# Selective scan, feed-forward and eight experts on one core: decay factors in PSUM, one buffer slot per state, C spread by TensorE, a GpSimd sum for chunk 1

**Profiler page.** One profiled execution on the slowest core, in us unless ns is written; L12 is line 12 of the kernel. 1 busy time (PEld: TensorE's weight loads), 2 busy tenths in 40 slices (PEclk: granted clock), 3 DMA queues, 4 the chain that ended last, 5 costly groups with the idle time before them and its releaser, 6 DMA issues.

```text
span 209.7 us, 2563 instructions; the slowest of 8 cores (203.0 to 209.7 us)
## 1 busy us (share of the span) xinstructions
PE 155.9 (74%) x846; PEld 127.2 (61%) x846; DVE 159.8 (76%) x211; ACT 83.8 (40%) x157; POOL 109.9 (52%) x77
## 2 busy tenths in 40 slices
PE   7470995657519993956784956579798999999990
PEld 5350872223213782853662944549597999999990
DVE  2489599999997679999999999965527666554533
ACT  5110999609997004221310211604143644445520
POOL 1257679999760199966986683943808010000001
PEclk9997698888996999799558896968888888888887
DMA  5960299896392011318950000000000000000000
GB/s 67 283 209 0 38 205 277 263 237 174 80 224 98 0 21 32 100 15 177 159 104 0 0 0 0 0 0 0 3 0 0 0 5 25 0 3 2 0 3 25
DMA packets 12946, 14.82 MB, mean 71 GB/s; under 512 B 1373, under 2 KB 7557, under 8 KB 12933
## 3 DMA queue, kind: packets, MB, share of 16 engines
q1 hardware_dynamic: 12501, 14.04, 28.1%
q10 hardware_dynamic: 432, 0.61, 1.3%
HBM read 14.33 MB, written 0.33 MB: 70 GB/s over the span
## 4 chain that ended last, share of the span: by engine, by line
issue 36%; DVE 32%; PE 12%; POOL 9%; DMA 6%; ACT 3%; DVEq 1%; POOLq 0%; ACTq 0%
DVE h L812 9%; DVE hc L836 8%; DMA b_rep<-bc_dram 5%; DVE xn L758 3%; POOL w L1046 3%; DVE hc L855 3%; POOL w_lo L1071 3%; POOL rstd L1033 2%; PE ps_m L497 2%; DVE hm L928 2%; DVE hc L851 1%; DVE w_hi L909 1%; DVE diag_d L961 1%; ACT dA L631 1%; PE ps_c L450 1%
## 5 line engine op out<-in xcount | busy, mean ns | idle before, releaser
L812 DVE TENSOR_TENSOR_SCAN h<-dA,w 128x512 f32<-128x512 f32 x32 | 58.3, 1849 | 0.1
L1046 POOL TENSOR_TENSOR w<-u,b_rep 128x512 f32<-128x512 f32 x31 | 55.1, 1806 | 4.7 <-DMA b_rep<-bc_dram 2.0
L673 ACT ACTIVATE sg<-ps_g 128x512 f32<-128x512 f32 x32 | 19.2, 599 | 58.9 <-PE ps_g L469 51.0
L1033 POOL TENSOR_TENSOR rstd<-ve,minus_half 128x2 f32<-128x2 f32 x8 | 6.4, 804 | 67.9 <-DVE ve L753 67.8
L928 DVE TENSOR_TENSOR hm<-sg,ps_u 128x512 f32<-128x512 f32 x32 | 21.8, 681 | 22.8 <-PE ps_u L469 15.6
L631 ACT ACTIVATE dA<-dt,a_neg 128x255 f32<-128x255 f32 x64 | 26.1, 494 | 14.3 <-DVE h L812 14.3
L412 PE MATMUL ps_y<-hc,ident 128*128 128x512 f32 x32 | 20.2, 772 | 14.6 <-DVE hc L836 14.6
L465 PE MATMUL ps_g<-x_hi,w_lo 128*128 128x256 f32 x64 | 24.2, 377 | 6.8 <-DVE hm L928 6.8
L1071 POOL TENSOR_TENSOR w_lo<-w_stage,w_hi 128x1024 fp32r<-128x1024 f32 x8 | 21.9, 2753 | 5.3 <-DVE w_hi L909 3.7
L465 PEld LDWEIGHTS ps_g<-x_hi,w_lo 128*128 128x128 f32 x64 | 14.7, 230 | 10.1 <-issue 9.8
L412 PEld LDWEIGHTS ps_y<-hc,ident 128*128 128x128 f32 x32 | 6.7, 228 | 22.9 <-DVE hc L836 20.0
(11 more groups left out here) (154 smaller groups left out, 330.8 us busy)
## 6 DMA issues: line engine op xcount, KB each, us to landing
b_rep<-bc_dram SPq DMA_DIRECT2D x15, 256.0 KB, 6.7
w_stage<-wg SPq DMA_DIRECT2D x8, 256.0 KB, 7.7
w_stage<-wu SPq DMA_DIRECT2D x8, 256.0 KB, 8.5
w_down<-wd SPq DMA_DIRECT2D x8, 256.0 KB, 6.7
c_rep<-bc_dram SPq DMA_DIRECT2D x8, 256.0 KB, 6.4
hc<-conv_rows ACTq DMA_DIRECT2D x1, 512.0 KB, 7.6
w_sb<-w SPq DMA_DIRECT2D x2, 256.0 KB, 9.0
xf<-x SPq DMA_DIRECT2D x2, 128.0 KB, 5.6
```

Of the source, the lines that this page charges most:

```text
L673: fn(sg[:, p % 2, :], ps_g[p % 2][:, :], ACT.Silu).then_inc(silu_ready, 1)
L812: nc.vector.tensor_tensor_scan(h[:, g % H_RING, :], dA[:, g % DA_RING, :, :].rearrange("p t l -> p (t l)"), w[:, g % W_RING, :], 0.0, ALU. ...
L1046: tt(both(w[:, g % W_RING, :]), both(u[:, c, :]), twice(b_rep[:, q % B_RING, tile(n % 2)]), ALU.mult).then_inc(w_ready, 1)
```

**Timings so far.**

| what | value |
|---|---|
| time, median of 3 runs | 212.46 us (212.32 to 212.69) |
| span of the profiled execution, slowest core | 209.7 us |
| TensorE matmul / VectorE / GpSimd / ScalarE busy | 155.9 / 159.8 / 109.9 / 83.8 us |
| chain that ended last | issue 36%, VectorE 32%, TensorE 12%, GpSimd 9%, DMA 6%, ScalarE 3% |
| VectorE busy, 40 slices, tenths | 2489599999997679999999999965527666554533 |
| TensorE busy, 40 slices, tenths | 7470995657519993956784956579798999999990 |

**Task.**

```python
x = x0 + x0 + mamba(layernorm(x0))          # the block's residual, and one around it
x = layernorm(x + ffn(layernorm(x)))        # relu feed-forward, 128 -> 512 -> 128
for wg, wu, wd in experts:                  # 8 experts, all applied to every position
    acc += (silu(x @ wg) * (x @ wu)) @ wd
out = layernorm(x + acc)
# inside mamba, for each channel d (256) and state n (16), over positions t:
h[d, n] = exp(dt[t, d] * A[d, n]) * h[d, n] + dt[t, d] * B[t, n] * xc[t, d]
y[t, d] = sum_n h[d, n] * C[t, n];  y = (y + D * xc) * silu(z)
```

**Patch.** The decay factors are written into PSUM, a ring of four banks for chunk 0 and of two for chunk 1; for chunk 1, states 2 to 15 are first made in SBUF and copied to PSUM later (`aside`, `bring`). w, state and product of one state share one slot of a ring of eight, each overwriting the one before. C of chunk 1 is spread over the partitions by TensorE into PSUM, as C of chunk 0 was, instead of by a broadcast DMA. The sum of chunk 1 over its states is a chain of additions into one tile, of which GpSimd does 14 and VectorE the last two; D*xc is put into that tile first by ScalarE. The expert pairs use three PSUM banks in rotation instead of four. Other steps move: `diag_d`, relu and the turned copies of chunk 0 from VectorE to ScalarE, casts of two weight tiles from VectorE to ScalarE, B's second pair of states from DMA to TensorE and ScalarE, the row of the convolution weights from a 512 KB broadcast DMA to a small one spread by TensorE. All order tables are written anew.

```diff
-    DA_RING, W_RING, H_RING, HC_RING, STAGE_RING, B_RING, C_RING = 14, 6, 3, 4, 3, 4, 4
+    SLOTS, STAGE_RING, B_RING = 8, 3, 4
...
-        ps_g = [bank("ps_g0"), bank("ps_g1")]
-        ps_u = [bank("ps_u0"), bank("ps_u1")]
...
+        ps_d = [bank(f"ps_d{k}") for k in range(4)]
+        ps_c = [bank("ps_c0"), bank("ps_c1")]
...
+        ps_e = [ps_c[1], ps_d[2], ps_d[3]]
...
+        def gate_bank(g):
+            return ps_e[2 * g % 3]
+        def up_bank(g):
+            return ps_e[(2 * g + 1) % 3]
+        def decay(g):
+            return ps_d[g % 4] if g < NS else ps_d[g % 2]
...
+            def aside(n):
+                exps(NS + n, dA[:, n - DIRECT, :, :], dA_stored)
+            def bring(n):
+                act.wait_ge(dA_stored, n - DIRECT + 1)
+                act.wait_ge(zeroed, 4)
+                act.wait_ge(scanned, steps(NS + n - 2))
+                fn(decay(NS + n)[:, :], dA[:, n - DIRECT, :, :].rearrange("p t l -> p (t l)"), ACT.Copy).then_inc(dA_ready, 1)
...
-                nc.vector.tensor_tensor_scan(h[:, g % H_RING, :], dA[:, g % DA_RING, :, :].rearrange("p t l -> p (t l)"),
-                                             w[:, g % W_RING, :], 0.0, ALU.mult, ALU.add).then_inc(scanned, 1)
+                nc.vector.tensor_tensor_scan(slot(g)[:, at], decay(g)[:, at], slot(g)[:, at], 0.0,
+                                             ALU.mult, ALU.add).then_inc(scanned, 1)
...
-                    c_pair = c_rep[:, q % C_RING, :]
+                    tt(both(slot(g)), both(slot(g)), twice(bank[:, tile(n % 2)]), ALU.mult).then_inc(read_out, 1)
...
-                tt(both(w[:, g % W_RING, :]), both(u[:, c, :]), twice(b_rep[:, q % B_RING, tile(n % 2)]),
-                   ALU.mult).then_inc(w_ready, 1)
+                tt(both(slot(g)), both(u[:, c, :]), twice(b_rep[:, q % B_RING, tile(g % 2)]), ALU.mult).then_inc(w_ready, 1)
...
-            def add(r, first, s):
+            def add(n):
+                if n == 0:
+                    pool.wait_ge(dx_ready, 1)
+                else:
+                    pool.wait_ge(chained, n)
+                pool.wait_ge(read_out, steps(NS + n))
+                tt(chain[:, :], chain[:, :], slot(NS + n), ALU.add).then_inc(chained, 1)
```

More of the change, by code:

```diff
@@ L235, in split_turn, with steps, slot, c_bank @@
             return (e - SPLITS.start // 2) % NE
-        def slot(c, n):
-            return hc[:, (n + c * (n // 4)) % HC_RING, :]
+        def steps(g):
+            return g + 1 + (g >= NS - 1)
+        def slot(g):
+            return slots[:, g % SLOTS, :]
+        def gate_bank(g):
+            return ps_e[2 * g % 3]
+        def up_bank(g):
+            return ps_e[(2 * g + 1) % 3]
+        def c_bank(q):
+            if q < NQ:
+                return ps_c[q % 2]
+            return ps_y if q in (NQ + 2, NQ + 4, NQ + 6) else ps_c[0]
+        def decay(g):
+            return ps_d[g % 4] if g < NS else ps_d[g % 2]
         def since(eng, s, value):
@@ L300, in _ @@
                 load_expert(e)
[L301 to L319, removed]
+            for name, numbers in placed(SP_AT, 0, 99):
+                if name == "expert":
+                    load_expert(*numbers)
+                if name == "down":
+                    load_down(*numbers)
+                if name == "store_bc":
+                    store_bc(*numbers)
+                if name == "b":
+                    load_b(*divmod(numbers[0], NQ))
+                if name == "tail_weights":
+                    sp.dma_start(wout_sb[:, :, :], wout.rearrange("(t p) n -> p t n", p=P)).then_inc(tailw_loaded, DMA)
+                    sp.dma_start(w1_sb[:, :], w1).then_inc(tailw_loaded, DMA)
+                    sp.dma_start(w2_sb[:, :, :], w2.rearrange("(k p) n -> p k n", p=P)).then_inc(tailw_loaded, DMA)
             for c in range(NCH):
@@ L341, in turn1, with conv @@
+            def turn1(c, dst):
                 pe.wait_ge(ln_done[0], c + 1)
                 pe.wait_ge(ident_made, 1)
-                turn(0, c, ps_g[c], xn[:, c, :, :].rearrange("p j d -> p (j d)"))
-            def conv(c, t):
-                if t == 0:
-                    pe.wait_ge(xnT_ready, c + 1)
-                since(pe, xc_ready, NT * (c - 1) + t + 1)
+                if c == 1:
+                    pe.wait_ge(xnT_ready, 1)
+                turn(0, dst, flat(xn[:, c, :, :]))
+            def conv(c, t, dst):
+                pe.wait_ge(xnT_ready, c + 1)
+                if c == 1 and t == 0:
+                    pe.wait_ge(w_first, 1)
+                    pe.wait_ge(b_copied[0], 1)
@@ L350, in conv @@
                 for k in range(TAPS):
-                    pe.wait_ge(wconv_made, k + 1)
-                    last = mm(ps_u[t][:, 0:L], wconv[:, k, blk(t)], xnT[:, c, k:k + L],
-                              start=(k == 0), stop=(k == TAPS - 1))
+                    since(pe, wconv_made, k + 1 if c == 0 and t == 0 else 0)
+                    last = mm(dst, wconv[:, k, blk(t)], xnT[:, c, k:k + L], start=(k == 0), stop=(k == TAPS - 1))
                 last.then_inc(conv_done, 1)
             def z(c):
-                pe.wait_ge(xnT_ready, c + 1)
@@ L366, in x_proj, with dt_proj @@
                 pe.wait_ge(xproj_loaded, DMA)
-                since(pe, bc_ready, c)
+                since(pe, sz_ready, NCH * c)
                 for t in range(NT):
-                    last = mm(ps_m[0:XP, 0:L], xproj_sb[:, t, :], xc[:, c, tile(t)], start=(t == 0), stop=(t == NT - 1))
+                    pe.wait_ge(xc_ready, NT * c + t + 1)
+                    last = mm(dst[0:XP, 0:L], xproj_sb[:, t, :], xc[:, c, tile(t)], start=(t == 0), stop=(t == NT - 1))
                 last.then_inc(xproj_done, 1)
-            def dt_proj(c):
+            def dt_proj(c, dst):
@@ L387, in spread, with sum_y @@
                 last.then_inc(s, 1)
-            def spread_b():
-                pe.wait_ge(bc_ready, 1)
-                spread(ps_b, 0, 0, b_spread)
             def spread_c(q):
-                pe.wait_ge(bc_ready, 1)
+                c = q // NQ
                 if q == 1:
-                    pe.wait_ge(w_first, 1)
-                since(pe, read_out, 2 * (q - 1))
-                spread(ps_cs[q % 2], 0, NS + 2 * q, c_spread)
-            def sum_y(q):
-                if q == 0:
+                    pe.wait_ge(bc_rows, 1)
+                before = 1 if q == NQ + 1 else 2
+                if q == NQ + 2:
+                    pe.wait_ge(ln_done[2], 1)
+                elif q >= before:
+                    pe.wait_ge(read_out, steps(2 * (q - before) + 1))
+                if c:
+                    pe.wait_ge(bc_ready, 2)
+                spread(c_bank(q), c, NS + 2 * (q % NQ), c_spread)
+            def sum_y(n):
+                if n == 0:
                     pe.wait_ge(dt_ready, NT)
@@ L421, in add_in @@
-            def add_in(a, dst):
-                for j in range(NJ):
-                    mm(dst[:, blk(j)], ident[:, :], a[:, j, :], start=(j == 0), stop=False)
-            def out_proj(c, dst):
-                if c == 0:
-                    add_in(xf[:, c, :, :], dst)
-                pe.wait_ge(y2_ready, c + 1)
-                pe.wait_ge(tailw_loaded, 3 * DMA)
-                for j in range(NJ):
-                    for t in range(NT):
+                if n < NS - 1:
+                    pe.wait_ge(read_out, steps(n))
+                    mm(ps_y[:, :], ident[:, :], slot(n), start=False, stop=False).then_inc(y_summed, 1)
+                else:
+                    for t in range(NT):
+                        pe.wait_ge(read_out, n + t + 1)
+                        mm(ps_y[:, tile(t)], ident[:, :], slot(n)[:, tile(t)], start=False, stop=t == 1).then_inc(y_summed, 1)
@@ L433, in out_proj, with add_in @@
+            def add_in(a, dst, first):
+                for j in range(NJ):
+                    mm(dst[:, blk(j)], ident[:, :], a[:, j, :], start=(first and j == 0), stop=False)
+            def out_proj(c, dst, done=True):
+                for t in range(NT):
+                    pe.wait_ge(y2_ready, NT * c + t + 1)
+                    for j in range(NJ):
                         last = mm(dst[:, blk(j)], y2[:, t * L + j * P:t * L + (j + 1) * P], wout_sb[:, t, :],
-                                  start=(c == 1 and j == 0 and t == 0), stop=(j == NJ - 1 and t == NT - 1))
@@ L435, in out_proj @@
-                last.then_inc(out_done, 1)
+                                  start=(c == 1 and j == 0 and t == 0), stop=(done and j == NJ - 1 and t == NT - 1))
+                if done:
+                    last.then_inc(out_done, 1)
             def turn23(k, c, dst):
                 pe.wait_ge(ln_done[k], c + 1)
-                turn(k, c, dst, xn[:, c, :, :].rearrange("p j d -> p (j d)"))
+                turn(k, dst, flat(xn[:, c, :, :]))
             def ffn1(c, f, dst):
-                if f == 0:
-                    pe.wait_ge(hT_ready, c + 1)
+                pe.wait_ge(hT_ready, c + 1)
@@ L444, in ffn1 @@
```

(330 more changed lines are left out.)

402 lines of the change are left out of this document (140 added, 262 removed), and 37 rows, old and new, of tables (ACT_AT, DVE_AT, PE_AT, POOL_AT).

**Predicted.** VectorE was taken to bound the kernel from first scan to tenth expert pair, 26.1 to 137.7 us. Savings of 3 before chunk 0, 7 in it and 22 after make 32 of 212.5 us: about 180 us, range 171 to 190.

**After the run.** Change in run time: -21.2%.

| | before | after |
|---|---|---|
| time, median | 212.57 us (212.32 to 212.69, 4 runs) | 167.37 us (166.94 to 167.77, 4 runs) |
| ratio of the two | | 0.788 (95% interval 0.786 to 0.791) |
| span of the profiled execution, slowest core | 209.7 us | 165.4 us |
| VectorE / GpSimd busy | 159.8 / 109.9 us | 118.2 / 96.3 us |
| ScalarE / TensorE matmul busy | 83.8 / 155.9 us | 96.8 / 138.7 us |

What follows compares the result with a forecast made beforehand.

Steps and rivals of the forecast that it cites:

- The rival: Scans stay at 1.85 us beside GpSimd, whose chain grows to 14 additions, 13 us more; about 219 us; slower given chance 0.05.
- The 219 us: Whole kernel's end time if scans stay at 1.85 us and GpSimd's longer chain holds up the last states and pairs.
- Ahead of the first scan: Before chunk 0: diagonals and casts that leave VectorE save about 3 us.
- Chunk 0: From 26.1 to 66.5 us: 16 times 1.92 us, with ScalarE waits 33 us against 40.4, so 7 saved.
- Chunk 1, 22 us: Between 66.5 and 137.7 us: scans, products, additions and steps to ScalarE save 22 us, net of TensorE and GpSimd-chain waits.
- the 72 us behind the tenth pair stay: After the tenth expert pair at 137.7 us: the remaining 72 us were forecast unchanged.
- Three banks instead of four: Expert pairs: should cost little, since a pair waits for the product two pairs earlier as before.

**Why the prediction was right in direction and too small.**

**What was right.** The forecast read from before that a scan and a product with C are slow because both their inputs lie in SBUF while GpSimd works, and that one operand in PSUM would free them; it put a scan at about 1.25 us, a product at 0.67 and a GpSimd product below 1.8. Measured: 1.21, 0.67 and 1.29. The main cause of the gain is this: with the decays and C of chunk 1 put back into SBUF, and all else as after, the kernel took 203.7 us against 167.4, so 36.3 of the 45.2 us (212.57 less 167.37) come from the place of these two operands. With the decays alone put back it lost 28.6 us, with C alone 5.4. That it is GpSimd and not the memory was shown for the scans with the decays left in SBUF and GpSimd's products cut to a thirty-second of their columns: six scans in succession, beside an idle GpSimd, took 1.2 us each. The trace of before shows it for scans and for products with C; VectorE and, below it, GpSimd:

```profile
62.99 2.33 DVE L812 TENSOR_TENSOR_SCAN h<-dA,w 128x512 f32<-128x512 f32 x2
...
98.58 0.66 DVE L836 TENSOR_TENSOR hc<-h,c_rep 128x512 f32<-128x512 f32 x1
```

```profile
71.02 0.70 POOL L1033 TENSOR_TENSOR rstd<-ve,minus_half 128x2 f32<-128x2 f32 x1 [10.21 <-DVE ve L753]
...
80.88 1.54 POOL L1033 TENSOR_TENSOR rstd<-ve,minus_half 128x2 f32<-128x2 f32 x1
...
99.32 2.12 POOL L1053 TENSOR_TENSOR hc<-hc 128x512 f32<-128x512 f32 x1 [1.74 <-DVE hc L836]
```

GpSimd is idle for 10.21 us up to 71.02 and for 1.74 us up to 99.32. In the first gap two scans from SBUF take 2.33 us, in the second a product with C from SBUF takes 0.66. One row was misread: the scan of 1.21 us at 80.72 was called alone, but GpSimd started a small instruction beside it at 80.88, and that took 1.54 us in place of 0.70. There GpSimd was the one held up.

The Trainium skill, page "SBUF — State Buffer", section "Who interferes with whom", says that an instruction of VectorE with at most one input in SBUF does not contend with GpSimd (outside the two-port modes), and that one with two does, against a GpSimd instruction that reads SBUF. This case's traces agree: 1.21 us for the scan with one input in SBUF beside a busy GpSimd, 2.0 with two.

**The rival.** That a scan would stay at 1.85 us because it still reads and writes its slot in SBUF, and that the longer GpSimd chain would then end the kernel at 219 us, did not come: the scan has one SBUF input left and runs at 1.21 us, and GpSimd's 14 additions take 1.28 us each, against 1.77 with the decays in SBUF. The 219 us were not worked out: 13 us on top of 212.5 would be 225.5, and the forecast does not say what it took off.

**Ahead of the first scan** the forecast had 3 us; the first scan starts 3.8 us earlier (22.36 against 26.14). **Chunk 0** was put at 33 us, 16 states of 1.92 us and 2 us of waits for ScalarE; it took 31.0. A state came to 1.71 us (the first eight run from 22.36 to 36.06), the waits inside chunk 0 to 0.6, and some 2 us went to casts and other steps between the states. These two terms were too small by 0.8 and 2.4 us.

**Chunk 1, 22 us, came about as forecast.** Between the end of chunk 0 and the tenth expert pair VectorE was to save 25 or 26 us (scans 9, products 7, additions 7, steps to ScalarE 2 to 3), less some 4 for TensorE and for waits on GpSimd's chain. Up to the tenth product the stretch shrank by 28.5 us, from 71.2 to 42.7. But a part of that is only moved: at the tenth product after still owes the last scan, three products, two additions and the gates, where before owes the gates alone. A cleaner mark is the addition that closes chunk 1's output projection, from which both kernels have the feed-forward and the remaining pairs ahead: 144.18 us in before, 109.29 in after. From the end of chunk 0 to this mark the time fell by 21.7 us, from 77.7 to 56.0. VectorE's scans in it gave back 8.8 us (28.0 to 19.2), its products with C 6.8 (17.5 to 10.7), its additions 5.6 (9.5 to 3.9), the steps that went to ScalarE 2.9. TensorE, for which over 25 us for ten pairs were reckoned, went from the first product to the tenth, nine pairs on, in 23.3 us (72.80 to 96.06), that is 2.6 us a pair, much as reckoned.

**The step that failed: "the 72 us behind the tenth pair stay".** They were left as they were because TensorE is full there, and they did not stay. Even with the moved work in them they came to 69.3 us, and from the closing addition to the end it is 65.5 us in before and 56.1 in after, 9.4 less. The forecast saving of 32 us falls 12 short of the span's 44.3, and 9 of the 12 are these. After is one pair ahead at the mark (twelve products done, in before eleven), which is worth 2.1 us, its steady pace. The other 7 us are TensorE's clock. Busy times by engine and granted clock (PEclk) of two cores of before in the same stretch:

```profile
core 3: us, PE busy (x) PEld busy (x) DVE busy (x) ACT busy (x) POOL busy (x), PEclk, DMA share, GB/s
144.00:203.00 59.00, 51.20 (x410) 49.06 (x409) 34.88 (x68) 25.35 (x48) 12.15 (x12) 0.98 0.02 6
...
core 4: us, PE busy (x) PEld busy (x) DVE busy (x) ACT busy (x) POOL busy (x), PEclk, DMA share, GB/s
144.00:203.00 59.00, 57.21 (x398) 54.99 (x397) 33.24 (x61) 25.24 (x47) 11.49 (x11) 0.81 0.01 3
```

and the same view of after, its slowest core:

```profile
core 1: us, PE busy (x) PEld busy (x) DVE busy (x) ACT busy (x) POOL busy (x), PEclk, DMA share, GB/s
...
110.00:165.00 55.00, 49.02 (x386) 46.92 (x385) 31.21 (x66) 25.20 (x47) 11.12 (x10) 0.97 0.02 6
```

Cores 3 and 4 of before pass the mark together (144.25 and 144.18 us), do the same work, and end at 203.0 and 209.7: 6.7 us for a clock of 0.98 (mostly the level of 2.4 GHz) against 0.81, between that level and the one of 1.2 GHz. Core 3 needs 58.8 us from the mark; less one pair that is 56.7, close to the 56.1 of after. The slowest core sets the time, so before paid for the clock and after, whose cores lie between 161.8 and 165.4 us, does not. It was no accident of one execution: in seven more runs of before the slowest core took 209.6 to 210.8 us. The kernel with both operands back in SBUF does not pay either: it passes the mark at 145.33 us, no earlier than before, has a clock of 1.00 from 160 us on in all eight cores, and needs 56.3 us from the mark to the end. So the 9 us that the two operands don't explain lie behind the mark, and most of them is this clock. What in the rest of the change keeps the clock up was not tested and stays open.

**Three banks instead of four** were forecast to cost little. In the steady stretch after does a pair in 2.08 us, which is also what core 3 of before does with four banks at clock 1.00. The wait is not quite as before, though: a pair's second group of matmuls now takes the bank of the first group of the pair before it.

**What to carry to other kernels.**

Where VectorE and GpSimd work side by side, look at the same instruction in two places of the trace, once beside a busy and once beside an idle GpSimd: if it doubles, move one of its inputs to PSUM (ScalarE or TensorE can put it there) before giving either engine less to do, since both get faster. When a change shortens an early stretch, don't carry the time of the later one over unchanged: here the same work took 6.7 us longer at a clock of 0.81 than at 0.98. And when work is moved across a mark, compare at a later mark that has it behind it in both kernels. With the slowest of eight cores as the metric, look at the clock of every core before calling a tail fixed.

**What the runs showed of the hardware that was not expected.**

In the places looked at, the two engines did not share but took turns, by whole instructions, and a small instruction can lose most. With the decays put back into SBUF, a GpSimd remainder of a weight cast started at 89.35 us and took its undisturbed 2.36 us, while a scan that started at 89.82 took 2.96 us, ending 1.07 us after it; here the lines of the two timelines of that run:

```profile
89.82 2.96 DVE L884 TENSOR_TENSOR_SCAN slots<-ring,slots 128x512 f32<-128x512 f32 x1 [4.00 <-ACT ring L668]
```

```profile
89.35 2.36 POOL L1096 TENSOR_TENSOR w_lo<-w_stage,w_hi 128x1024 fp32r<-128x1024 f32 x1 [2.61 <-ACT w_hi L691]
```

It is the same at 112.20 us in that run: a scan of 2.99 us, ending 1.08 us after the remainder that started at 111.73. The other way round, with GpSimd's products also cut to 16 columns, such a product took 0.22 us with no scan beside it but 0.54 us in the mean (2.43 us for the three at 26.86 us). And TensorE's clock in one execution differed for tens of microseconds between cores that run the same program: from 160 to 200 us of before it was 0.81 on cores 4 and 5, 0.94 on cores 0 and 1, and 1.00 on cores 2, 3, 6 and 7, although cores 4 to 7 lie on one die.
